# Initialisation moved into the main block of a four-stage transformer pipeline: loads in the order of use, a semaphore per use, stencil coefficients behind the first iteration

**Trace summary.** How to read it: one execution, slowest core, us unless ns; L and a number is a source line. 1 busy time by engine, 2 the same in 40 slices (tenths; PEclk the granted TensorE clock), 3 DMA queues, 4 the chain that set the end, 5 groups by cost and what they waited for, 6 DMA issues and landing times.

```text
span 2155.6 us, 43073 instructions
## 1 busy us (share of the span) xinstructions
PE 2016.0 (94%) x13272; PEld 1639.2 (76%) x13272; DVE 1389.0 (64%) x4453; ACT 1364.2 (63%) x3651; POOL 1418.0 (66%) x1194
## 2 busy tenths in 40 slices
PE   3589999999999999999999999999999999999986
PEld 3367778787788877777877777787877778787765
DVE  2586666776766677676667767667766766776531
ACT  0276666766666676666666666667666666766651
POOL 0266667777666777666677766667776667777653
PEclk9999999999999999999999999999999999999998
DMA  5243332333323233332333333333333332333310
GB/s 178 79 161 113 107 126 96 125 134 130 120 95 128 107 119 135 135 120 94 119 117 119 130 140 113 101 106 130 119 130 131 110 113 99 136 119 130 118 64 10
DMA packets 113031, 251.27 MB, mean 117 GB/s; under 512 B 19427, under 2 KB 83171, under 8 KB 96611
## 3 DMA queue, kind: packets, MB, share of 16 engines
q1 hardware_dynamic: 112994, 250.84, 33.5%
HBM read 242.42 MB, written 8.39 MB: 116 GB/s over the span
## 4 chain that ended last, share of the span: by engine, by line
PE 78%; issue 6%; DVE 6%; DVEq 3%; ACT 2%; POOLq 1%; POOL 0%; ACTq 0%
PE G L393 21%; PE G L387 18%; PE ST L365 10%; PE G L372 5%; PE G L379 5%; PE ST L401 5%; PE G L423 3%; PE C L409 3%; PE G L433 3%; PE G L434 3%; PE G L365 2%; DVE edge L541 1%; DVEq L542 1%; DVE inv_wide L533 1%; PE G L426 1%
## 5 line engine op out<-in xcount | busy, mean ns | idle before, releaser
L553 POOL TENSOR_TENSOR bias<-mask_far,bias 128x512 f32<-128x512 f32 x512 | 689.1, 1365 | 15.3 <-POOLq L341 15.3
L448 ACT ACTIVATE probs<-probs,neg_max 128x256 f32<-128x256 f32 x1024 | 509.0, 499 | 217.3 <-DVE neg_max L511 206.3
L511 DVE CUSTOM_DVE_ANT_0 probs<-ST,bias 128x256 f32<-128x256 f32 x1024 | 382.8, 416 | 230.8 <-PE ST L401 229.4
L365 PE MATMUL ST<-ident,probs 128*128 128x128 f32 x2048 | 275.9, 275 | 3.1 <-ACT probs L448 2.7
L365 PEld LDWEIGHTS ST<-ident,probs 128*128 128x128 f32 x2048 | 236.2, 141 | 50.3 <-issue 25.3
L556 POOL TENSOR_TENSOR prod<-coef,y 128x512 f32<-128x512 f32 x192 | 252.2, 1313 | 32.6 <-issue 23.0
L387 PE MATMUL G<-hT,w_ex 128*128 128x256 f32 x1024 | 237.2, 385 | 18.3 <-ACT hidden L454 17.5
L387 PE MATMUL G<-hT,w_ff 128*128 128x256 f32 x1024 | 236.9, 380 | 1.1 <-ACT hT L441 1.1
L393 PE MATMUL G<-w_ex,hidden 128*128 128x256 f32 x1024 | 235.9, 385 | 0.0
L548 POOL TENSOR_TENSOR rstdB<-varB,consts 128x2 f32<-128x2 f32 x96 | 67.6, 704 | 252.7 <-POOLq L341 252.5
L387 PEld LDWEIGHTS G<-hT,w_ex 128*128 128x128 f32 x1024 | 189.3, 190 | 58.0 <-ACT hidden L454 30.3
(11 more groups left out here) (162 smaller groups left out, 3604.1 us busy)
## 6 DMA issues: line engine op xcount, KB each, us to landing
bias<-in_fside SPq DMA_DIRECT2D x128, 1024.0 KB, 4.8
w_ex<-in_L_cond_Wo SPq DMA_DIRECT2D x32, 1024.0 KB, 5.3
w_ex<-in_L_cond_Wi SPq DMA_DIRECT2D x32, 1024.0 KB, 7.2
ex_rows<-in_ex_rows SPq DMA_DIRECT2D x32, 384.0 KB, 6.5
xT<-in_xT SPq DMA_DIRECT2D x32, 256.0 KB, 2.7
x<-in_x SPq DMA_DIRECT2D x32, 256.0 KB, 2.6
out<-res SPq DMA_DIRECT2D x32, 256.0 KB, 2.2
w_ff<-in_L_cond_W SPq DMA_DIRECT2D x2, 1024.0 KB, 10.0
```

What stands on the lines that cost most here:

```text
L365: last = pe.transpose(dst[:, c, r * P:(r + 1) * P], src[:, r, c * P:(c + 1) * P], ident[:, :])
L448: return act.activation(p, p, ACT.Exp, scale=-1.0, bias=neg_max[:, h % 2, r, h:h + 1], accum_out=denom[:, r, column(h):column(h) + 1])
L511: return dve.tensor_tensor_reduce(out=probs[:, h % RING, r, :], in0=ST[h % HEADS_PER_GROUP][:, r, :], in1=bias[:, h // HEADS_PER_GROUP % B ...
L553: return pool.tensor_tensor(out=t, in0=mask_far[:, :, :], in1=t, op=ALU.subtract)
```

**Starting point.**

- time, median of 3 runs: 2158.8 us (2158.43 to 2159.13)
- profiled execution: time, span: 2157.42 us, 2155.6 us
- busy share of the span: PE, PEld, DVE, ACT, POOL: 94%, 76%, 64%, 63%, 66%
- PE busy in 10:20, 30:40, 50:60, 90:100 us: 0.00, 9.15, 0.59, 7.64 us
- DMA in 10:20, 20:30, 30:40, 40:50 us: 354, 366, 72, 0 GB/s
- issue of the third DMA (`t_i`), and of the last (`expert`): 1.64, 27.45 us
- end of the coefficients on DVE, first issue of the pipeline (`xT`): 52.07, 52.34 us

**Computes.**

```python
h = silu(noise_encoding(t) @ W1 + b1) @ W2 + b2            # [32, 512], t per batch
scale, shift = h @ Wsc + bsc, h @ Wsh + bsh
# layer 0: LN over the whole 256 x 256 plane
o = silu(scale * LN(x) + shift) @ W_in + b_in
x = silu(scale * LN(o) + shift) @ W_out + b_out + x
# layer 1: attention with 16 heads, then a feed-forward of 1024
scale1, shift1 = split(silu(sin_emb(timestep)) @ W_ada + b_ada)
a = LN(x) * (1 + scale1) + shift1
p = softmax(where(mask, -inf, q @ k.T / 4 + bias))         # q, k, v from a
a = a + (p @ v) @ Wo + bo
x = a + gelu2((LN(a) * g2 + beta2) @ W1 + b1) @ W2 + b2
# layer 2: one of 8 experts per batch
x = LN(gelu(x @ Wi[e] + bi[e]) @ Wo[e] + bo[e] + x) * gamma[e] + beta[e]
# layer 3: finite differences of A_grid * x and B_grid * x, both [.., 256, 256]
df = -(grad(A0*x, 1) + grad(A1*x, 2)) + 0.5 * (grad2(B0*x, 1) + grad2(B1*x, 2) + 2 mixed terms of B2*x)
out = maximum(x + df * dt, 0)
```

**Modification.** The first block is gone. Each engine's initialisation stands ahead of its pipeline program in the one block that is left, and each load has a semaphore for its use. SyncE issues what the conditioning needs first, in the order of use; ScalarE issues ten loads on its own queue after its last activation of the conditioning. The buffers that stage the early weights and the grids are others, so that the pipeline's first loads don't collide with them. On VectorE the coefficients come after the first iteration; GpSimd, TensorE and SyncE have waits of their own there. TensorE begins the first product when the sines are there, and does the modulation in two halves.

```diff
-            @block.vector
-            def _(dve):
-                dve.wait_ge(cond_loaded, 16 * 14)
...
+        def program(eng, body, after_first):
...
+            body(eng, *stages(0))
+            if after_first is not None:
+                after_first()
+            for i in range(1, STAGES):
                 body(eng, *stages(i))
...
+        front_loads = [(w_in, "L0_cond_W_in"), (w_out, "L0_cond_W_out"), (w_k, "L1_cond_Wk"), (w_v, "L1_cond_Wv")]
+        late_loads = [(w_o, "L1_cond_Wo"), (w_ff1, "L1_cond_W1"), (w_ff2, "L1_cond_W2")]
...
+            def _(sp):
...
+                sp.dma_start(cols[:, :], d["cols"]).then_inc(small_loaded, 16)
...
+                sp.dma_start(s_w1, d["L0_cond_W1"]).then_inc(w1_loaded, 16)
...
+                program(sp, sync_body, experts_may_load)
...
+            def _(pool):
...
+                pool.memset(v[:, :, :], 0.0).then_inc(v_end_cleared, 1)
+                pool.wait_ge(front_loaded, 16 * 8)
+
+                def coefficients():
+                    pool.wait_ge(coefs_made, 1)
+
+                program(pool, pool_body, coefficients)
...
+            def _(dve):
+
+                def coefficients():
+                    dve.wait_ge(grids_loaded, 16 * 5)
+                    A0, A1, B0, B1, B2 = grids
+                    dve.tensor_scalar(coef[:, K_MIXED, :, :], B2, 0.5, None, ALU.mult)
...
+                dve.wait_ge(small_loaded, 16 * 3)
+                dve.tensor_copy(t_f[:, 1, :], t_i[:, :])
...
+                dve.wait_ge(w_q_loaded, 16)
+                dve.tensor_scalar(w_q[:, :, :], w_q[:, :, :], -1.0 / math.sqrt(HD), None, ALU.mult)
...
+                dve.wait_ge(mlp_mm, 3)
...
+                dve.drain().then_inc(cond_ready, 1)
+                dve.wait_ge(norm_loaded, 16 * 3)
+                dve.wait_ge(front_loaded, 16 * 8)
+                dve.wait_ge(v_end_cleared, 1)
+
+                program(dve, vector_body, coefficients)
...
+            def _(act):
...
+                act.activation(hid[:, 4:8, :], hid[:, 0:4, :], ACT.Tanh).then_inc(silu_tanh, 1)
+                for dst, name in late_loads:
+                    act.dma_start(dst[:, :, :], d[name].rearrange("(c p) n -> p c n", p=P)).then_inc(late_loaded, 16)
+                for dst, name in ((firstT, "firstT"), (secondT, "secondT")):
+                    act.dma_start(dst[:, :, :], d[name].rearrange("(c p) n -> p c n", p=P)).then_inc(stencil_loaded, 16)
+                for a in range(2):
+                    act.dma_start(grids[a], d["L3_cond_A_grid"][a, :, :].rearrange("(c p) n -> p c n", p=P)).then_inc(grids_loaded, 16)
...
+                program(act, scalar_body, None)
...
+                pe.wait_ge(w1_loaded, 16)
+                pe.wait_ge(sines_ready, 1)
...
+                pe.wait_ge(ada_loaded, 16)
+                pe.wait_ge(emb_ready, 1)
+                modulation(0)
+                modulation(1)
+                pe.wait_ge(w2_loaded, 16)
+                pe.wait_ge(mlp_act, 1)
...
+                modulation(2)
+                modulation(3)
...
+                pe.wait_ge(front_loaded, 16 * 8)
+                pe.wait_ge(tables_made, 2)
+                pe.wait_ge(w_q_scaled, 1)
+                pe.wait_ge(cond_ready, 1)
+
+                def late_weights():
+                    pe.wait_ge(late_loaded, 16 * len(late_loads))
+                    pe.wait_ge(stencil_loaded, 16 * 2)
+
+                program(pe, tensor_body, late_weights)
```

More of the change, by code:

```diff
@@ L122, in build_program @@
         F = G[2]
-        stage = bias[:, :, :, :, :].rearrange("p a b c n -> p (a b c n)")
+        stage = probsT[:, :, :, :].rearrange("p a c n -> p (a c n)")
         s_w1, s_ada = stage[:, 0:512], stage[:, 512:1536].rearrange("p (c n) -> p c n", c=2)
-        grids = stage[:, 1536:4096].rearrange("p (a c n) -> p a c n", a=5, c=CH)
         s_w2 = w_ex1[:, :, :].rearrange("p a n -> p (a n)").rearrange("p (c n) -> p c n", c=4)
         s_wsc, s_wsh = (w_ex2[:, i:i + 4, :] for i in (0, 4))
-        ang = half_w[:, :, :].rearrange("p c (a n) -> p (c a) n", n=BATCHES)
@@ L132, in build_program @@
-        emb = gate[:, :, :].rearrange("p c (a n) -> p (c a) n", n=BATCHES)
-        hid = h1[:, :, :].rearrange("p c (a n) -> p (c a) n", n=BATCHES)
-        t_f = x0[:, 0, 0:3 * BATCHES].rearrange("p (a n) -> p a n", n=BATCHES)
-        t_i = ctx.enter_context(nc.sbuf_tensor("t_i", [P, BATCHES], i32))
-        weights_loaded, cond_loaded, expert_loaded = sem("weights_loaded"), sem("cond_loaded"), sem("expert_loaded")
-        w_q_loaded, v_end_cleared = sem("w_q_loaded"), sem("v_end_cleared")
@@ L139, in build_program @@
-        ident_zeroed, tables_made, edges_cleared = sem("ident_zeroed"), sem("tables_made"), sem("edges_cleared")
+        grids = [hidden[:, 4:6, :], hidden[:, 6:8, :], res[:, :, :], x2[:, :, :], xn2[:, :, :]]
+        ang = field[:, :, :].rearrange("p c (a n) -> p (c a) n", n=BATCHES)
+        emb = y[:, 1, :].rearrange("p (a n) -> p a n", n=BATCHES)
+        hid = diff[:, 0, :, :].rearrange("p c (a n) -> p (c a) n", n=BATCHES)
+        t_f = y[:, 0, 0:3 * BATCHES].rearrange("p (a n) -> p a n", n=BATCHES)
@@ new lines, in build_program @@
+        t_i = ctx.enter_context(nc.sbuf_tensor("t_i", [P, BATCHES], i32))
+        small_loaded, w1_loaded, w2_loaded, heads_loaded = sem("small_loaded"), sem("w1_loaded"), sem("w2_loaded"), sem("heads_loaded")
+        ada_loaded, norm_loaded, front_loaded, w_q_loaded = sem("ada_loaded"), sem("norm_loaded"), sem("front_loaded"), sem("w_q_loaded")
+        late_loaded, stencil_loaded, grids_loaded, expert_loaded = sem("late_loaded"), sem("stencil_loaded"), sem("grids_loaded"), sem("expert_loaded")
@@ L140, in build_program @@
+        w_q_scaled, coefs_made, cond_ready = sem("w_q_scaled"), sem("coefs_made"), sem("cond_ready")
+        ident_zeroed, tables_made, edges_cleared, v_end_cleared = sem("ident_zeroed"), sem("tables_made"), sem("edges_cleared"), sem("v_end_cleared")
         angles_ready, sines_ready, emb_ready = sem("angles_ready"), sem("sines_ready"), sem("emb_ready")
@@ L143, in build_program @@
         consts_made = sem("consts_made")
[L145 to L186, removed]
-            @block.vector
-            def _(dve):
-                dve.wait_ge(cond_loaded, 16 * 14)
[L192 to L237, removed]
-                for c in range(4):
-                    dve.tensor_scalar(cond_all[:, :, 4 + c], F[:, 1, c * BATCHES:(c + 1) * BATCHES], cols[:, C_ADA + c:C_ADA + c + 1],
-                                      1.0 if c < 2 else 0.0, ALU.add, ALU.add)
-                dve.wait_ge(w_q_loaded, 16)
-                dve.tensor_scalar(w_q[:, :, :], w_q[:, :, :], -1.0 / math.sqrt(HD), None, ALU.mult)
-                dve.tensor_scalar(q_cols[:, :], cols[:, C_BQ:C_BQ + CH], -1.0 / math.sqrt(HD), None, ALU.mult)
-                A0, A1, B0, B1, B2 = (grids[:, a, :, :] for a in range(5))
-                dve.tensor_scalar(coef[:, K_MIXED, :, :], B2, 0.5, None, ALU.mult)
-                dve.tensor_copy(coef[:, K_ROW, :, :], A0)
-                dve.tensor_copy(coef[:, K_MIDDLE, :, :], B1)
-                dve.tensor_scalar(coef[:, K_SECOND, :, :], B0, 0.5, None, ALU.mult)
-                dve.tensor_scalar(prod[:, 0, :, :], A1, 0.5, None, ALU.mult)
-                dve.tensor_scalar(prod[:, 1, :, :], B1, 0.5, None, ALU.mult)
-                dve.drain()
-                dve.tensor_tensor(out=coef[:, K_RIGHT, :, :], in0=prod[:, 1, :, :], in1=prod[:, 0, :, :], op=ALU.subtract)
-                dve.tensor_tensor(out=coef[:, K_LEFT, :, :], in0=prod[:, 1, :, :], in1=prod[:, 0, :, :], op=ALU.add)
-                N = DIM
-                ec = edge_coef
-                dve.wait_ge(edges_cleared, 1)
-                for side, j, k in ((0, 0, -1.5), (0, 1, 2.0), (0, 2, -0.5), (1, 1, 0.5), (1, 2, -2.0), (1, 3, 1.5)):
-                    col = j + (N - 4) * side
-                    dve.tensor_scalar(ec[:, 0, :, side, j], B2[:, :, col], k, None, ALU.mult)
-                for side, j, kb, ka in ((0, 0, 2.0, 1.5), (0, 1, -2.5, -2.0), (0, 2, 2.0, 0.5), (0, 3, -0.5, 0.0),
-                                        (1, 0, -0.5, 0.0), (1, 1, 2.0, -0.5), (1, 2, -2.5, 2.0), (1, 3, 2.0, -1.5)):
-                    col = j + (N - 4) * side
-                    dve.tensor_scalar(edge[:, 0, :, side, j], A1[:, :, col], ka, None, ALU.mult)
-                    dve.tensor_scalar(edge[:, 1, :, side, j], B1[:, :, col], kb, None, ALU.mult)
-                dve.drain()
-                dve.tensor_tensor(out=ec[:, 1, :, :, :], in0=edge[:, 0, :, :, :], in1=edge[:, 1, :, :, :], op=ALU.add)
-            @block.scalar
-            def _(act):
-                act.wait_ge(angles_ready, 1)
-                act.activation(emb[:, 0:3, :], ang[:, 12:15, :], ACT.Sin).then_inc(sines_ready, 1)
-                act.wait_ge(silu_half, 1)
-                act.activation(emb[:, 5:7, :], emb[:, 3:5, :], ACT.Tanh).then_inc(silu_tanh, 1)
-                act.wait_ge(silu_half, 2)
```

(184 more changed lines are left out.)

**Predicted.** TensorE bounds the steady state, but one conditioning chain sets the head's end. Statistics 22.6 us earlier, less 1.4 us coming back, make 21.2 us less: 2138 us predicted, range 2132 to 2145.

**Effect.** Run time went down by 1.1%.

The changed kernel takes 2136.13 us (median of 4 runs, 2135.2 to 2138.29), against 2158.97 us for the kernel before on the same chip (4 runs, 2158.43 to 2161.78): a ratio of 0.9893 with a 95% interval of 0.9876 to 0.991, or 22.8 us less. The profiled execution took 2136.06 us.

The account below looks back on a forecast made before the run.

Parts of the forecast that it names:

- forecast sum: Whole kernel: statistics 22.6 us earlier, less 1.4 us that come back behind the first iteration, makes 21.2 us less.
- the 22.6 forecast: Head: the first statistics begin at about 32.5 us in place of 55.13, 22.6 us earlier.
- The start of the chain: Head, VectorE: the timestep's cast needs only the third, small load; starts at about 6.6 instead of 18.65 us, worth 12.0.
- The chain's own shortening: Conditioning, cast to end: earlier first product 1.7 us, modulation in bubble 0.85, w_q scaling 0.6; 3 us in all.
- The coefficients no longer ahead: Head, VectorE: the coefficients, 46.80 to 52.07 us before, no longer stand ahead of the first statistics; 5.3 us.
- The bare load of the first batch: Head: the change of block is no longer ahead of the first statistics; no size of its own given.
- What comes back in the gap behind the first iteration: VectorE, before the second iteration's residual: coefficients of 5.3 us in a gap of 3.87 us cost 1.4 us.
- The weights, said to land by 30 us: Head: weights keep their bytes and land by 30 us; ScalarE, issuing ten, isn't needed before about 38 us.
- The rest, said to shift whole: Pipeline after the head: should shift whole, since its code is the same; no loss put on it.
- the loss of 1 us per iteration: Pipeline: other phases between loads and engines lose about 1 us in some 32 iterations, giving 2170 us; slower 0.02.

**Why the prediction was right.**

The main cause: the pipeline's first statistics begin 23.25 us earlier, at 31.88 instead of 55.13 us, because the conditioning chain starts with its own first load and nothing else stands between it and the pipeline. By the two timelines 12.15 us come from the earlier cast, 3.05 from the chain itself (25.10 us from the cast to the end of the conditioning in place of 28.15), 5.27 from the coefficients that no longer stand ahead, and 2.78 from the end of the first block with the bare load of `xT` behind it (0.28 us in place of 3.06). TensorE is busy for 2016.0 us before and after, and a pass of the loop takes 63.18 us in both: the whole schedule moved forward. The medians fell from 2158.97 to 2136.13 us, 22.8 us; the profiled spans by 21.4 us (the profiled execution of the kernel before took 2157.42 us, less than its median).

That the forecast sum, 21.2 us, meets the 21.4 of the spans to 0.2 us is in part luck: the head gave 0.65 us more than the 22.6 forecast, the gap behind the first iteration took 0.3 us less, and a loss of about 1 us in the fill, which had no term, took both back. Term by term:

- **The start of the chain, put at 12.0 us.** The cast moved from 18.65 to 6.50 us, 12.15. With the waits alone split by use, in the kernel before, it moved to 6.54, and the time fell to 2150.92 us. There the first product waited until 14.60 us for `W_ada`, a weight that is loaded late in the old order: from the cast to this product 8.06 us passed in place of 6.43, so that 1.6 us of the earlier start were lost to the order of the loads.
- **The chain's own shortening, put at 3 us: 1.7 by the earlier first product, 0.85 by half of the modulation in the bubble ahead of the heads, 0.6 by the scaling of `w_q`.** 3.05 us in all. With TensorE's old order put back in the changed kernel, which undoes the first two terms, the statistics began 2.84 us later (1.84 at the first product, the rest by the start of the heads), and the time was 2140.77 us. The scaling was the small one: it held up the coefficients by 0.40 us before (46.40 to 46.80 us), not 0.6.
- **The coefficients no longer ahead, 5.3 us.** Put back ahead of the first iteration, they delayed the statistics by 7.58 us, 2.67 of it a wait for the last grid, and the time was 2143.53 us.
- **The bare load of the first batch.** With the initialisation in a block of its own again the statistics waited for `xT` until 35.15 us, 3.27 us later; the time was 2144.26 us, some 3.5 us of it lost in the loop, where a pass took 63.30 us.
- **What comes back in the gap behind the first iteration, put at 1.4 us.** 1.09 us: the residual that starts the second iteration began 22.16 us earlier, the statistics 23.25.
- **The weights, said to land by 30 us.** Mis-sized: the last grid was issued at 26.05 us and took 8.7 us to land, to about 34.8. It cost nothing, as the coefficients began at 51.92, and ScalarE was needed only at 37.97 us.
- **The rest, said to shift whole.** The loop did; the fill lost about 1 us, from 22.16 us of lead at the residual to 21.16 in the fourth iteration; 1.14 us went between the second and third iteration, by the copy of the batch's conditioning that VectorE makes once in each (22.56 to 21.42). The step that was missing is TensorE's clock. In the second iteration TensorE had been idle for 1.52 us ahead of the scores (`ST<-k_half,q`) in both kernels, and had run in pieces ahead of that (busy for 2.90 of 5 us from 105 us before, 2.36 of 5 us from 83 us after). Before, the granted clock fell at about 115.5 us, behind the scores; after, at about 87.2, ahead of them. TensorE's timeline, before:

```profile
86.46 3.75 PE L372 MATMUL G<-x1T,w_q 128*128 128x256 f32 x8 [1.37 <-ACTq L1006]
90.01 2.70 PE L372 MATMUL G<-x1T,w_k 128*128 128x256 f32 x8
...
95.49 1.99 PE L372 MATMUL G<-gate,w_in 128*128 128x256 f32 x8 [0.55 <-DVE gate L491]
...
111.02 1.15 PE L401 MATMUL ST<-k_half,q 32*128 32x256 f32 x16 [1.52 <-ACT probsT L940]
114.66 2.97 PE L379 MATMUL G<-w_out,gate 128*128 128x256 f32 x8 [2.50 <-DVE gate L491]
```

and after:

```profile
63.91 3.37 PE L205 MATMUL G<-x1T,w_q 128*128 128x256 f32 x8 [1.36 <-ACTq L839]
67.11 1.89 PE L205 MATMUL G<-x1T,w_k 128*128 128x256 f32 x8
...
72.08 1.99 PE L205 MATMUL G<-gate,w_in 128*128 128x256 f32 x8 [0.85 <-DVE gate L324]
...
87.62 2.09 PE L234 MATMUL ST<-k_half,q 32*128 32x256 f32 x16 [1.52 <-ACT probsT L773]
92.43 3.78 PE L212 MATMUL G<-w_out,gate 128*128 128x256 f32 x8 [2.72 <-DVE gate L324]
```

The scores and the products with `w_out` take 0.94 + 0.81 = 1.75 us more, at a granted clock of 0.50 from 88 to 97 us, the lower of the two levels (1.2 GHz). In the other direction the products with `w_q` and `w_k`, from the start of the first to the end of the last, take 5.09 us in place of 6.25. That leaves 0.6 of the 1.14 us. The rest stands in two of TensorE's waits for VectorE's `gate`: 0.85 in place of 0.55 us ahead of `w_in`, and 2.72 in place of 2.50 ahead of `w_out`; why these grew is open. That the clock is behind the fill's loss is read from these two traces; no run holds it fixed.

The change's words name two queues. They are no part of the cause: with all loads on one queue, in the same order of need, the kernel took 2136.69 us, and the queue moved 340 GB/s where two moved 352 to 370. Nor is the loss of 1 us per iteration there that was given as the way to a slower kernel: the period stayed at 63.18 us.

What the head gained or lost and the times don't agree exactly. With the waits alone split the lead of 10.41 us at the first batch became 6.7 us at the end, and with the old order on TensorE a loss of 2.84 us became 5.2. Each lost about 2.3 us of its lead over the kernel before between these copies in the third and fourth iterations, and only these two showed the clock falling around and behind the copy of the third, twice, with TensorE busy when it rose again. That the clock cost these 2.3 us is read from the traces; no run was made that tests it.

**What to carry to other kernels.**

In the head of this pipelined kernel the time ahead of the first instruction of the first stage counted almost in full (23.25 us there, 21.4 of the span), although TensorE was busy for 94% of the span; ask of each wait which bytes its instruction reads, order the loads by that, and load the first batch's data before the initialisation ends. Work that only a later stage needs belongs into a gap behind the first iteration: 5.2 us of coefficients cost 1.09 us in a gap of 3.9 us. Trace one instruction through all iterations before you ascribe a difference: here it parted head, fill and loop, and showed 2 to 4 us that were lost elsewhere than where the edit acts.

**What the runs showed of the hardware that was not expected.**

- **A pass of the loop can be longer by 0.12 us with the same instructions.** With the initialisation in a block of its own, and all else as in the changed kernel, VectorE was idle for some 0.18 us in each of 28 passes ahead of one copy, put down to issue; a pass took 63.30 us instead of 63.18. The total, some 3.5 us, is as large as the edit's own cost in the head (3.27). What makes the wait is open.
- **The granted clock reads 1.00 where the durations say that it was the lower level.** In the kernel before it reads 1.00 up to 115 us, yet the eight products with `w_in` take 654 ns each (mean) from 62 us and 392 ns from 95 us, as in the loop. In the changed kernel the record shows 0.50 from 60 to 66 us, where the products with `w_q` take 594 ns; ahead of its first change, at about 46 us, it reads 1.00, though those with `w_in` take 644 ns from 39 us. The conditioning's weight loads take 327 to 333 ns in both kernels, as those of the slow products do (330), against 190 in the loop. So the start of the kernel, conditioning included, most likely ran at the lower level, and the record holds only what came behind its first change. The Trainium skill, page "TensorE: Matmul & The Clock Gate", section "Part 1: The HAM clock gate", says that "the default state is throttled, and activity releases the throttle"; by that rule the head starts at the lower level, and the 654 ns agree. The release by activity isn't borne out in the conditioning, where the measurement decides: in the changed kernel TensorE is busy for 18.9 us from 10 to 30 us, and the weight loads up to the end of that stretch still take 333 ns.
- **The fill takes different times with the same bodies.** The bodies of the fill's iterations are the same in all seven kernels, but the stretches at the lower level came at other instructions, and the part from VectorE's copy of the conditioning in the second iteration to that in the fourth took 102.19 us before, 103.25 to 103.63 in the changed kernel and three of its variants (coefficients ahead again, one queue, two blocks), 105.56 with the old order on TensorE, and 106.58 with the waits alone split. One execution of each kernel was traced, and the untraced runs of the kernel before alone lie between 2158.18 and 2161.4 us beside one another; so it isn't shown that the place of these stretches belongs to the kernel and not to the single execution.
